# Attention's root and norm one step earlier, and every feed-forward stage with them

## The edit

On GpSimd the root of slot t-2 is made in step t, behind the out bias; before, it was the root of slot t-3 at the head of the step. VectorE normalizes slot t-2 in step t, where it was t-3. Scale and shift move from t-4 to t-3, the back bias from t-5 to t-4. `at_stage` gives each feed-forward stage a step number lower by one. The sends and the units of the shared expert move down by one step too, and the condition in `first` follows.

```diff
-        UNITS = {66: (0,), 67: (1,), 68: (2,), 69: (3,), 70: (4,), 71: (5, 6), 72: (7,), 73: (8,), 74: (9,), 75: (10,), 76: range(11, 2 * NG)}
+        UNITS = {65: (0,), 66: (1,), 67: (2,), 68: (3,), 69: (4,), 70: (5, 6), 71: (7,), 72: (8,), 73: (9,), 74: (10,), 75: range(11, 2 * NG)}
...
         def at_stage(t, n):
 
-            return tile(t - n) if slot(t - n) and layer(t - n) == "ca" else None
+            n = t - n + 1
+            return tile(n) if slot(n) and layer(n) == "ca" else None
...
-        SEND_STEP = {CA_SLOT[n // TQ * TQ + TQ - 1] + 13 + n % TQ: n for n in range(SLOTS)}
+        SEND_STEP = {CA_SLOT[n // TQ * TQ + TQ - 1] + 12 + n % TQ: n for n in range(SLOTS)}
...
-                pe.wait_ge(xc_lo_done, min(CA_SLOT[c] + 8, NS))
+                pe.wait_ge(xc_lo_done, min(CA_SLOT[c] + 7, NS))
...
-                if slot(t - 3):
-                    norm(t - 3)
+                if slot(t - 2):
+                    norm(t - 2)
...
                 if slot(t - 3):
-                    root_of(t - 3)
-                if slot(t - 4):
-                    gain_and_bias(t - 4)
-                if slot(t - 5) and layer(t - 5) == "ca":
-                    add_back_bias(t - 5)
+                    gain_and_bias(t - 3)
+                if slot(t - 4) and layer(t - 4) == "ca":
+                    add_back_bias(t - 4)
...
                 if slot(t):
                     add_out_bias(t)
+                if slot(t - 2):
+                    root_of(t - 2)
```

## What the kernel has to compute

```python
a = attention(x, x, tgt_mask, sa_wq, sa_wk, sa_wv, sa_wo, sa_bo)          # 16 heads of 64
x = layernorm(x + a, ln1_g, ln1_b)
a = attention(x, enc_output, src_mask, ca_wq, ca_wk, ca_wv, ca_wo, ca_bo)
x = layernorm(x + a, ln2_g, ln2_b)
h = jax.nn.gelu(x @ fc1_w + fc1_b, approximate=False)
x = layernorm(x + h @ fc2_w + fc2_b, ln3_g, ln3_b)
...
x = x + jnp.tanh(g_xattn[0]) * _L0_xattn_ref(_layernorm(x), ctx_1024, ...)
x = x + jnp.tanh(g_ffn[0]) * _L0_ffn_ref(_layernorm(x), ...)   # shared expert + 2 of 8 routed experts
```

## The kernel as it stood

| what | before |
|---|---|
| time, median of 3 (lowest to highest) | 879.94 us (875.46 to 882.22) |
| time of the profiled execution | 880.19 us |
| its span | 878.5 us |
| TensorE busy | 779.2 us (89%) |
| VectorE busy | 627.0 us (71%) |
| ScalarE busy | 603.4 us (69%) |
| GpSimd busy | 537.4 us (61%) |
| TensorE's mean granted clock | 0.966 |

### Profiler output for the unedited kernel

The page is one execution under the profiler, slowest core; times in us unless marked ns, Lnnn a source line. Parts: engine busy times, 40 slices in busy tenths (PEclk is TensorE's granted clock), DMA queues, the critical chain, the costliest instruction groups (busy, mean ns, idle before and its releaser), DMA issues.

```text
span 878.5 us, 37255 instructions
## 1 busy us (share of the span) xinstructions
PE 779.2 (89%) x15938; PEld 681.9 (78%) x15938; DVE 627.0 (71%) x1478; ACT 603.4 (69%) x1000; POOL 537.4 (61%) x958
## 2 busy tenths in 40 slices
PE   4899999999999899999999999999986676999960
PEld 3778788888888798889888888888875554899950
DVE  3767877888889987887787788778776566344424
ACT  3677677888888788877878887888784232466630
POOL 2335656566766686568757846765676373377770
PEclk9999999999999999999999999999998799899995
DMA  7594485621110000000000000000000010333328
GB/s 206 205 290 104 101 197 142 165 59 30 34 31 18 6 24 13 6 13 22 10 6 22 18 6 12 19 13 6 13 18 17 16 53 26 86 105 110 104 73 290
DMA packets 75923, 59.05 MB, mean 67 GB/s; under 512 B 6160, under 2 KB 68496, under 8 KB 75504
## 3 DMA queue, kind: packets, MB, share of 16 engines
q1 hardware_dynamic: 71216, 47.21, 20.0%
q0 software_dynamic: 4544, 9.45, 3.2%
HBM read 24.62 MB, written 29.92 MB: 62 GB/s over the span
## 4 chain that ended last, share of the span: by engine, by line
PE 61%; DVE 15%; ACT 12%; issue 5%; POOL 4%; DMA 2%; SPq 0%; POOLq 0%; DVEq 0%
PE ps L33 10%; PE ps L34 10%; PE ps L35 10%; PE ps L401 6%; PE ps L389 4%; PE ps L378 4%; PE ps L412 4%; POOL y_rows L1161 3%; PE ps L517 3%; PE ps L438 2%; PE ps L416 2%; DVE a_o_lo L783 2%; ACT f_h L632 2%; ACT L632 2%; ACT a_o_hi L622 2%
## 5 line engine op out<-in xcount | busy, mean ns | idle before, releaser
L1080 POOL TENSOR_TENSOR a_prob<-a_prob,a_rtotal 128x512 f32<-128x512 f32 x128 | 132.4, 1055 | 58.9 <-DVE a_rtotal L779 58.8
L783 DVE TENSOR_TENSOR a_o_lo<-ps,a_o_hi 128x1024 f16<-128x1024 f32 x64 | 78.0, 1219 | 49.9 <-ACT a_o_hi L622 49.7
L603 ACT ACTIVATE a_qT<-ps 128x1024 f32<-128x1024 f32 x64 | 66.0, 1031 | 61.8 <-PE ps L35 61.7
L613 ACT ACTIVATE a_prob<-a_prob 128x512 f32<-128x512 f32 x128 | 75.7, 623 | 41.6 <-DVE a_prob L769 41.6
L1161 POOL DMA_INDIRECT y_rows<-a_pT,a_early x78 | 74.7, 958 | 42.6 <-issue 21.9
L769 DVE TENSOR_TENSOR a_prob<-ps,a_top 128x512 f32<-128x512 f32 x128 | 82.4, 685 | 2.2
L766 DVE TENSOR_REDUCE a_top<-ps 128x16 f32<-128x1024 f32 x64 | 77.6, 1212 | 7.2 <-PE ps L378 7.2
L378 PEld LDWEIGHTS ps<-a_kT,a_qT 64*64 64x64 f32 x4096 | 73.8, 135 | 10.8 <-issue 6.7
L378 PE MATMUL ps<-a_kT,a_qT 64*64 64x64 f32 x4096 | 74.1, 218 | 5.6 <-issue 5.6
L1155 POOL DMA_INDIRECT rows<-f_pay,f_at_i x64 | 65.0, 1015 | 21.2 <-issue 15.7
L622 ACT ACTIVATE a_o_hi<-ps 128x1024 f16<-128x1024 f32 x64 | 65.7, 1026 | 17.3 <-PE ps L401 16.7
(11 more groups left out here) (220 smaller groups left out, 2813.7 us busy)
## 6 DMA issues: line engine op xcount, KB each, us to landing
rows<-a_early SPq DMA_DIRECT2D x16, 1056.0 KB, 9.8
a_early<-rows SPq DMA_DIRECT2D x39, 132.0 KB, 2.4
a_early<-in_late SPq DMA_DIRECT2D x10, 256.0 KB, 5.4
c_all<-in_ctxT SPq DMA_DIRECT2D x1, 2048.0 KB, 12.7
x_gated<-in_x SPq DMA_DIRECT2D x4, 512.0 KB, 8.0
f_pay<-f_pay SPq DMA_DIRECT2D x32, 64.0 KB, 1.8
x_all<-y_rows SPq DMA_DIRECT2D x8, 256.0 KB, 5.4
c_all<-y_rows SPq DMA_DIRECT2D x8, 256.0 KB, 6.0
```

What stands on the lines that cost most here:

```text
L783: nc.vector.tensor_tensor(o_lo[:].rearrange("p c b s -> p b c s"), pair[2].rearrange("p b (c s) -> p b c s", c=8), o_hi[:].rearrange("p c ...
L1080: nc.gpsimd.tensor_tensor(p, p, rtotal[:, r].unsqueeze(2).to_broadcast([P, 8, S]), ALU.mult).then_inc(prob_done, 1)
```

## On the chip

New time over old: 1.007, so slower.

The changed kernel takes 884.81 us in the median of 14 runs (878.94 to 889.88); the kernel before, timed 14 times as well, takes 879.17 us (874.43 to 882.22). The ratio is 1.007, with a 95% interval of 1.0048 to 1.0092: slower, by 5.6 us.

The account below looks back on a forecast made before the run. The prediction took TensorE as the bound through most of the run and feed-forward steps handing tiles between engines in the drain; -5.4 + 1.5 gave about -4 us, so 876 us, range 869 to 881.

Parts of the forecast that it names:

- TensorE bounds the kernel where the change acts: Through most of the run TensorE is the bound: 97.69 of 100 us busy between 400 and 500 us.
- the norm's new tie to the root: VectorE's norm needs GpSimd's same-step root; a delay of some tenths is absorbed by 1.44 us idle, no TensorE wait.
- a wait of the norm as the way to a slower kernel: Late GpSimd holds up VectorE's norm: 0.3 us in each of 64 steps, 894 us; slower by over 1%: 0.05.
- one step falls out of the drain: After the last attention step, feed-forward stages come one step earlier, so one drain step of 5.4 us goes.
- one tile's work moves into the full part: One tile's feed-forward moves from drain into TensorE-bound part: 2 to 2.5 us, partly hidden, counted as 1.5 us.

## Looking back

### Why the prediction was wrong

**That TensorE bounds the kernel where the change acts: held for the middle, not for the first third.** The prediction read the bound between 400 and 500 us, where TensorE is busy for 97.69 of 100 us. The changed kernel loses 9.8 us between slots 7 and 27 (89 to 296 us), about two thirds of it by slot 15, and nothing after slot 27. In that first third VectorE has more to do, because it also normalizes the input and splits weights: between 200 and 300 us it is busy for 88.65 of 100 us in the kernel before, against 79.16 between 400 and 500 us. TensorE, from 165 to 285 us, is busy for 116.92 us in the kernel before and for 112.66 us in the changed one.

**That the norm's new tie to the root is absorbed: this is the step that failed.** The prediction called it new that the norm needs a root made in the same step. That was so before too; new are two other things. The root stands behind GpSimd's other small work of the step, and it needs moments that VectorE makes in the same step. That the delay is absorbed was argued from one step at 400 us, where VectorE idles for 1.44 us before its large subtraction. It holds there: the norm doesn't wait. It fails up to step 26, where GpSimd starts its step only behind VectorE's input moments: the norm waits 21.5 us in 18 slots. The idle time before the large subtractions, 21.4 us over steps 3 to 14 and 4.8 us over steps 15 to 26 in the kernel before, is down to 2.2 and 0 us. The prediction named a wait of the norm as the way to a slower kernel, at 894 us and with a chance of 0.05, but spread evenly over 64 steps and priced as waiting alone.

**The main cause is that wait together with what follows it, and for what follows the prediction had no term.** In steps 3 to 14 attention's root became GpSimd's last work before it multiplies the probabilities, so the norm it releases runs beside that multiplication: 1.06 us in step 13 for a norm that took 0.28, and 1.28 us for the split of weights behind it, 0.41 before. VectorE's busy time grew by 12.5 us with the same instructions. With two useless small operations (about 1.1 us) put between the root and the multiplication in 27 steps, the wait stayed (20.7 against 21.5 us), every norm took at most 0.351 us, and the kernel took 876.72 us instead of 884.81. Up to 4.1 us of that may come from splits that overlapped in the kernel before too; the other 4.0 us are the change's own. With the same two ahead of the root, which keeps the overlap and lengthens the wait, it took 906.51 us. The wait and the overlap add up on one path, and its slack takes the wait alone, not both. The other single case, the overlap without the wait, was tried only for the splits: with the root of the input's normalization moved behind attention's root, no wait is listed and no norm is long, the splits take 19.3 us, and the kernel takes 876.42 us. A long norm without the wait was not tried.

The trace of the kernel before held a sign of the overlap. Once, in step 27, a norm starts just behind the multiplication (VectorE's line, then GpSimd's):

```profile
291.71 1.07 DVE L799 TENSOR_SCALAR x_all<-x_all,a_mv,a_rstd 128x128 f32<-128x128 f32 x1
...
291.66 2.05 POOL L1080 TENSOR_TENSOR a_prob<-a_prob,a_rtotal 128x512 f32<-128x512 f32 x2 [0.57 <-DVE a_rtotal L779]
```

The Trainium skill says on the page "SBUF — State Buffer", section "SBUF: two separate sides", that VectorE and GpSimd share one pair of ports, an exclusive lock held for a whole instruction, so that the other blocks instead of getting half the rate. On VectorE this concerns an instruction in a 2-port mode, or one with two inputs in SBUF while GpSimd's reads SBUF. The traces agree: in step 13 of the changed kernel the pair of multiplications starts at 155.41 us and takes 2.04 us, so its first half ends near 156.4 us (an estimate, half of the pair); the norm, begun at 155.47 us, ends at 156.53 us, and the split ends at 157.73 us, behind the second half's end near 157.5 us. The large subtraction, which has one of its two inputs in PSUM, takes 1.21 to 1.23 us whether it starts during a multiplication or not. No run here shows the ports themselves.

**That one step falls out of the drain: right in kind, and in size partly by luck.** It was put at 5.4 us, the distance of two turns of the normalized tile. In the drain of the kernel before these turns are 5.4 to 9.6 us apart, and the prediction took the shortest distance without saying which step goes. From slot 63's maximum to the end pass 229.8 and 230.5 us in the two kernels with the feed-forward in its old place, and 227.1, 223.9, 224.3, 222.2 and 226.6 us in the five with it one step earlier, 5.3 us less in the mean, with one profiled execution each. The changed kernel itself, the first of the five, got only 2.7 us; why the five differ by up to 5 us stays open.

**That one tile's work moves into the full part, at 1.5 us: at most roughly right.** With the norms short again, slots 7 to 27 still take 3.2 us (with the small operations behind the root) to 5.2 us (with the input's root moved behind) more than before, and slots 27 to 63 take 0.8 to 1.7 us less. That leaves some 2 to 4 us, of which the moved tile may be a part; it was not isolated.

**The sum.** The forecast was -4 us. With the norms short again the change stands at 876.42 and 876.72 us against 878.77 us for the kernel before, about 2 us less, which can't be told from no change (intervals 0.9963 to 1.0013 and 0.9953 to 1.0015). The 8 us between these and the changed kernel are the failed step: the wait and the overlap together.

### What to carry to other kernels

Before a dependency between two engines is tightened, look at what the releasing engine does next: if it is a long operation on SBUF, the released VectorE instruction starts right beside it and may take three to four times as long, as norm and split did here (1.06 against 0.28 us, 1.28 against 0.41 us). A few small operations of GpSimd, best ones that are needed anyway, belong in between; from step 15 on the feed-forward's root did this unasked. And read the slack where it is least, not in the steady middle: here the steps that also prepare input and weights decided, and 20 of 64 slots were enough to lose more than the drain gave. Last, look in the profile before a change for the same instruction at two durations: here the norm stood at 0.25 us in the median and 1.069 us at most.

### What the runs showed of the hardware

The overlap's cost stands in no list of waits. It appears as longer busy time of the engine that came second. Over all seven kernels a norm of 128x128 elements took 1.05 to 1.11 us when it started during a GpSimd multiplication of 128x512, and 0.25 to 0.48 us at all other times. Between two such multiplications in a row the VectorE instruction got its turn: the norm ended about 0.1 us after the first, by the estimate that each takes half of the pair's 2.04 us, while the second was next on GpSimd. The other way round GpSimd paid: where the norm started 0.16 us ahead of the multiplications, it took 0.26 us and they took 2.33 us instead of 2.04. So added work on an engine with time to spare (GpSimd's busy time from 536.4 to 564.9 us) made the kernel 8.1 us faster, only through where it stood; the same work ahead of the root made it 21.7 us slower.
